# Attention and mixture-of-experts kernel: score stacks copied from SBUF to SBUF, and TensorE's side products in smaller pieces

## The chip, the cores and the metric

One NeuronCore of a Trainium2 chip runs the whole kernel. The metric is the time of one execution in microseconds (us) on the device.

## What is computed

The input is `x` of shape 16 x 512 x 256 (batch, sequence, width) in fp32. Two blocks follow each other, both wrapped in a layer norm before and after and a residual sum:

```python
# attention block: 16 heads of 16
qkv = einsum('bsh,oh->bso', layernorm(y) * gamma + beta, W_qkv) + b_qkv   # y = layernorm(x)
scores = q @ k^T / sqrt(16);  probs = softmax(scores);  ctx = probs @ v
att = y + ctx @ W_out^T + b_out
x = x + layernorm(att)
# expert block: 8 experts, 2 chosen per token by a router
out = sum over the 2 chosen experts of w * down(silu(gate(t)) * up(t))    # t = layernorm(x)
x = x + layernorm(out)
```

The change touches the attention block alone.

## The kernel before

**Number format.** Products run in fp32r on operands split into a high and a low part: `split3` makes a product from three (hi x hi, hi x lo, lo x hi). For the scores the three parts are stacked on top of each other: a head has 16 dimensions, so q = (hi, hi, lo) and k = (hi, lo, hi) stand on 48 partitions, and one matmul with 48 rows gives the exact product. These stacks are the tiles `q_st` and `k_st`. They hold four groups `g` of four heads; one half of the partitions (from 0 or from 64, index `a`) holds one head of a pair, and a slot (of `SLOTS` = 2) holds a pair.

**Two score products.** Softmax needs the row maximum. So every score block is computed twice: once as `sm` (128 queries x 512 keys, VectorE takes its maximum into `mx`), and, two groups later, transposed as `stp` with two more stack rows that subtract the maximum; ScalarE takes the exponential of `stp` into `probs`. The maxima come into the stack by `mt` (a transpose on TensorE), `max_rows` on SyncE (a DMA into the DRAM tensor `mt_d`, a wait for its landing, two DMAs from there into `q_st`).

**The schedule.** Work runs in iterations `b`, one for each of the 16 batch rows, each of 16 steps `s`; step `s` belongs to group `g = s // 4` and has four turns `r`. In each turn TensorE makes one `sm` (of the group two ahead, `ga = (g + 2) % 4`) and one `stp`. There are two PSUM banks for `sm` and two for `stp`, so an `sm` waits until VectorE's maximum of two turns earlier is done. After turn 1 come 8 records of the context product `cacc` (`context_part`). The iterations are software pipelined: in iteration `b` the projections of `b + 1` and the output work of `b - 1` and `b - 2` are made beside the score products. Which is made where stands in a hand-written table, `USES`: step, kind, index, lag. The kinds are `zt` (transposes of the normed input), `qk` and `v` (projections), `mt`, `cx`, `cn`, `xt`, `ct` (transposes and small products), `out` (output projection) and `lg` (router logits). Each use runs in one piece; the uses of a step come after turn 3 (`TURN["pe"]` is 3 for all). They share the three PSUM banks `misc`, in rotation. ScalarE and VectorE have tables `extras` of their own by step, with turns from `TURN` (1, 1, 1 for ScalarE; 1, 2, 3 for VectorE). On VectorE `stats1`, `stats3` and `lna` are spread over the turns, one of four tiles in each; `y`, `stats4` and `xn2` run as four instructions behind each other.

**The stacks.** A projection `qk` i (i = 0, 1 are q and k of the head pairs of groups 0 and 1; i = 2, 3 those of groups 2 and 3) goes from PSUM into `qk_hi` (ScalarE) and `qk_lo` (VectorE). `write_qk` on SyncE then writes it to the DRAM tensor `qk_d` (12 DMAs of 64 x 512 for two projections), and `stack` waits until all of them have landed and reads a group back into `q_st` and `k_st` (4 DMAs of 48 x 1024). All of it stands in one queue, SyncE's, in this order within an iteration: `max_rows` 1, `stack` 3, `write_qk` of projections 0 and 1 and `stack` 0 of the next batch row, `max_rows` 2, `stack` 1, `max_rows` 3, `write_qk` of 2 and 3 and `stack` 2, `max_rows` 0, a DMA of zeros. A stack can only be overwritten when the `stp` products of its old content are done (`st_full`). TensorE waits for a stack (`stack_in`) at turn 0 of the step that begins a group, and for the maxima (`m_in`) at the same place.

Of the kernel before, what the change touches and what calls it, by code (L numbers as in the profile page):

```python
# [5 lines left out]
F32 = mybir.dt.float32  # L6
# [20 lines left out]
def split3(pe, out, stat_hi, stat_lo, mov_hi, mov_lo):  # L27
# [3 lines left out]
    for c in range(n):  # L31
# [17 lines left out]
def prepare_weights(nc, W, x, w_qkv, b_qkv, w_out, b_out, gamma, beta, xn2_d, table_d, sum_d, cleared):  # L49
# [193 lines left out]
    (6, "out", 0, -1),  # L243
    (7, "out", 1, -1),
    (8, "mt", 3, 0), (8, "xt", 1, -2),
    (9, "cx", 1, 0),
    (10, "qk", 2, 1),
    (11, "qk", 3, 1),
    (12, "mt", 0, 1), (12, "lg", 0, -2),
    (13, "cx", 2, 0), (13, "ct", 0, -3),  # L250
    (14, "v", 0, 1),
# [5 lines left out]
BY_TILE = ("stats1", "stats3", "stats4", "y", "lna", "xn2")  # L257
SPREAD = ("stats1", "stats3", "lna")
CONTEXT_AT = 1
STACK = 4 * 16  # L260
WRITES = 12 * 16
LOADED = (2 * 9 + 4) * 16

TURN = {"pe": (3, 3, 3), "act": (1, 1, 1), "dve": (1, 2, 3)}


def turn_of(engine, kind, n):

    return 3 if kind == "ctx" else TURN[engine][n]


BANK = {(kind, i): n % NB for n, (_, kind, i, _) in enumerate(USES)}


def attention(nc, W, R, x, y_d, x2_d, xn2_d, table_d, sum_d, qk_d, mt_d, wm_d, router, w_src, w_max, cleared):
# [6 lines left out]
    with ExitStack() as ctx:  # L282
# [66 lines left out]
        qk_w = [sem(f"qk_w{c}") for c in range(2)]  # L349
# [54 lines left out]
        with nc.Block() as block:  # L404
            @block.sync
            def _(sp):
                sp.dma_start(wr[:], router.rearrange("(c p) e -> p c e", p=P)).then_inc(wr_in, 16)

                def write_qk(i, c, k):

                    wait(sp, free["qk"], 4 * i + 2 * c + k + 1)
                    carry(sp, sp_passed)
                    if k == 0:
                        wait(sp, stack_in[2 * c], STACK * i)
                        wait(sp, stack_in[2 * c + 1], STACK * i)
                    for r, src in enumerate((qk_hi, qk_lo, qk_hi) if k else (qk_hi, qk_hi, qk_lo)):
                        for a in range(2):
                            sp.dma_start(qk_d[k, c, a, r], src[a * HALF:(a + 1) * HALF, 2 * c + k, :].bitcast(F32)).then_inc(qk_w[c], 16)
# [1146 lines left out]
```

## Time and profile before

| | |
|---|---|
| median of 3 runs | 2123.08 us (2119.1 to 2123.99) |
| the profiled execution, its own time | 2131.73 us |
| its span, first to last instruction | 2130.2 us |
| TensorE, busy share | 82% |
| VectorE | 63% |
| ScalarE | 49% |
| GpSimd | 41% |
| mean granted TensorE clock | 0.869 of full speed |
| the same, four windows of 100 us from 600 us on | 0.93, 0.93, 0.88, 0.93 |

The attention iterations fill the time from about 45 to 1,320 us; the expert block follows. Busy shares over the whole span mix both. An iteration is a quarter-by-quarter repetition, so one row by time from the middle of the run stands for its 15 neighbours. `PEld` is the load of TensorE's stationary operand, which runs beside the products. `SPq` is SyncE's queue: its row for a DMA gives the time that the queue is held to issue it, not the transfer.

### The profile page before, as it was taken

The numbers are of one execution on the slowest core, as the hardware profiler recorded it, in microseconds if no ns is written. First come the engines' busy times: TensorE is split into PE (matmuls) and PEld (weight loads), VectorE is DVE, ScalarE is ACT, GpSimd is POOL, SyncE is SP. The second block draws the span as 40 slices with busy tenths as digits, with TensorE's granted clock in tenths as the row PEclk, the third lists the DMA queues.
The fourth block names the chain that finished last, engine by engine and source line by source line (L and its number), as shares of the span: only waits on it lengthen the run. The fifth ranks groups of instructions, "written<-read, shape, count | busy, mean of one in ns | idle before, by whom it ended". The sixth has DMA issues, their size and how long they took to land. (4 is left out here: it accounts for less than half of the span.)

```text
span 2130.2 us, 40526 instructions
## 1 busy us (share of the span) xinstructions
PE 1736.4 (82%) x11404; PEld 1083.6 (51%) x11404; DVE 1344.9 (63%) x2818; ACT 1043.4 (49%) x1877; POOL 872.0 (41%) x1104
## 2 busy tenths in 40 slices
PE   2678888988989889988999888512999899999940
PEld 1333344444444444444444444312888788888840
DVE  5566978887888887888888777541333233333328
ACT  1145556566566655656656556421444344444425
POOL 3001111233333423423423313463666566666648
PEclk9578889899999998989989889555999999999975
DMA  5445644545456455455554453432588676667648
GB/s 161 128 116 161 182 136 117 153 117 144 121 130 160 103 135 149 112 132 144 124 141 115 107 129 117 139 109 41 101 162 163 108 103 105 100 99 103 105 84 272
DMA packets 247661, 273.13 MB, mean 128 GB/s; under 512 B 121905, under 2 KB 185393, under 8 KB 247409
## 3 DMA queue, kind: packets, MB, share of 16 engines
q1 hardware_dynamic: 177024, 154.81, 31.0%
q0 software_dynamic: 45040, 87.33, 19.2%
q10 hardware_dynamic: 25472, 29.36, 4.3%
q8 instruction: 75, 1.23, 0.2%
q14 instruction: 50, 0.40, 0.1%
HBM read 138.91 MB, written 113.87 MB: 119 GB/s over the span
## 5 line engine op out<-in xcount | busy, mean ns | idle before, releaser
L811 ACT ACTIVATE probs<-stp 128x512 f32<-128x512 f32 x1024 | 573.2, 598 | 525.9 <-PE stp L709 520.0
L1031 DVE TENSOR_REDUCE a_mx<-sm 128x1 f32<-128x512 f32 x1024 | 680.9, 683 | 224.4 <-PE sm L701 221.4
L701 PE MATMUL sm<-k_st,q_st 48*128 48x512 f32 x1024 | 476.4, 519 | 115.0 <-DVE a_mx L1031 74.8
L709 PE MATMUL stp<-q_st,k_st 50*128 50x512 f32 x1024 | 464.5, 519 | 28.4 <-DMA q_st<-mt_d 26.0
L701 PEld LDWEIGHTS sm<-k_st,q_st 48*128 48x128 f32 x1024 | 190.3, 206 | 484.9 <-DVE a_mx L1031 298.2
L679 PE MATMUL cacc<-probs,v_aug 128*32 128x512 f32 x2048 | 311.4, 684 | 1.3 <-ACT probs L811 1.2
L1362 DVE SCALAR_TENSOR_TENSOR e_h<-ps_u,u_scale,e_sg 128x512 f32<-128x512 f32 x142 | 106.6, 751 | 309.8 <-PE ps_u L1282 308.0
L1252 POOL DMA_INDIRECT sum_d<-e_yw,e_pair x142 | 226.6, 1596 | 178.7 <-ACT e_yw L1336 143.4
L709 PEld LDWEIGHTS stp<-q_st,k_st 50*128 50x128 f32 x1024 | 184.7, 204 | 48.3 <-issue 20.0
L1280 PE MATMUL ps_g<-e_x_t,we_hi 128*128 128x256 f16 x568 | 156.3, 275 | 57.6 <-DMA e_x_t<-e_xg 57.3
L1325 ACT ACTIVATE e_sg<-ps_g,g_scale 128x512 f32<-128x512 f32 x142 | 97.5, 687 | 196.1 <-PE ps_g L1282 189.8
L492 POOL TENSOR_SCALAR a_rs<-a_st 128x4 f32<-128x4 f32 x48 | 11.8, 246 | 437.2 <-DVE a_st L828 437.2
L1241 POOL DMA_INDIRECT e_xg<-xn_d,e_pair x142 | 141.4, 996 | 52.2 <-issue 43.0
L1281 PE MATMUL ps_g<-e_x_t,we_hi 128*128 128x256 f16 x568 | 156.1, 275 | 0.0
L1282 PE MATMUL ps_g<-e_x_t,we_lo 128*128 128x256 f16 x568 | 156.0, 275 | 0.0
L1282 PE MATMUL ps_u<-e_x_t,we_lo 128*128 128x256 f16 x568 | 156.0, 275 | 0.0
L1281 PE MATMUL ps_u<-e_x_t,we_hi 128*128 128x256 f16 x568 | 156.0, 275 | 0.0
L1280 PE MATMUL ps_u<-e_x_t,we_hi 128*128 128x256 f16 x568 | 156.0, 275 | 0.0
L1293 PE MATMUL ps_y<-we_hi,e_h_t 128*128 x568 | 154.8, 273 | 0.7 <-DVE e_h_t L1367 0.7
L1294 PE MATMUL ps_y<-we_hi,e_h_t 128*128 x568 | 154.8, 273 | 0.0
L1295 PE MATMUL ps_y<-we_lo,e_h_t 128*128 x568 | 154.8, 273 | 0.0
L533 POOL DMA_INDIRECT table_d<-pay,a_row_i x128 | 129.9, 1015 | 47.7 <-issue 34.1
(199 smaller groups left out, 3004.0 us busy)
## 6 DMA issues: line engine op xcount, KB each, us to landing
qk_d<-qk_hi SPq DMA_DIRECT2D x256, 128.0 KB, 2.4
q_st<-qk_d SPq DMA_DIRECT2D x128, 192.0 KB, 3.4
k_st<-qk_d SPq DMA_DIRECT2D x128, 192.0 KB, 4.4
qk_d<-qk_lo SPq DMA_DIRECT2D x128, 128.0 KB, 3.8
y_d<-a_y POOLq DMA_DIRECT2D x16, 512.0 KB, 4.5
a_xp<-in_L_attn_hidden_states POOLq DMA_DIRECT2D x16, 512.0 KB, 7.8
a_yp<-y_d POOLq DMA_DIRECT2D x16, 512.0 KB, 8.8
sum_d<-zeros SPq DMA_DIRECT2D x16, 512.0 KB, 3.9
```

What stands on the lines that cost most here:

```text
L679: last = te.matmul(cacc[32 * h:32 * h + 32, :], v_aug[:, jq, HG * gq + h, :], probs[:, jq % 2, h, :], start=(jq == 0), stop=(jq == 3), ski ...
L701: te.matmul(sm[r % 2][:], q_st[at:at + KR, ga, slot, t * P:(t + 1) * P], k_st[at:at + KR, ga, slot, :], start=True, stop=True).then_inc(sm ...
L709: te.matmul(stp[r % 2][:], k_st[at:at + KM, g, r // 2, j * P:(j + 1) * P], q_st[at:at + KM, g, r // 2, :], start=True, stop=True).then_inc ...
L811: sc.activation(probs[:, j % 2, r, :], stp[r % 2][:], ACT.Exp, scale=HD ** -0.5).then_inc(exp_done, 1)
L1031: ve.reduce_max(mx[:, ga % 2, row:row + 1], sm[r % 2][:], AX_X).then_inc(max_done[r % 2], 1)
L1252: pool.indirect_dma_start(sum_d, bass.IndirectOffsetOnAxis(ap=pair[:, k, s, 2:3], axis=0), yw[:, k % 4, s, :], None, compute_op=ALU.add).t ...
L1280: te.matmul(out, weight("hi", e, at, P), x_hi, start=(c == 0), stop=False)
L1281: te.matmul(out, weight("hi", e, at, P), x_lo, start=False, stop=False)
L1282: last = te.matmul(out, weight("lo", e, at, P), x_hi, start=False, stop=(c == 1))
L1293: te.matmul(out, hh_, weight("hi", e, at, 256), start=(c == 0), stop=False)
L1294: te.matmul(out, hl_, weight("hi", e, at, 256), start=False, stop=False)
L1295: last = te.matmul(out, hh_, weight("lo", e, at, 256), start=False, stop=(c == 3))
```

## The change

1. `write_qk` and the tensor `qk_d` are gone. `stack` now copies straight from `qk_hi` and `qk_lo` into `q_st` and `k_st`, for each head and each of the three parts by itself: 16 partitions x 512 (every fourth partition of the source), 24 DMAs for a group instead of 4, and 96 for an iteration instead of 24 + 16. ScalarE, before it overwrites `qk_hi`, waits for the stacks instead of the writes.
2. Each entry of `USES` has a tuple of turns, and a use with two turns runs as two pieces (`split3` by chunks of the contraction for `qk`, by halves of the tokens for `v` and `out`). Other uses are placed at turn 0, 2 or 3. `v` 1 moves from step 0 to step 15 of the iteration before.
3. ScalarE's and VectorE's tables name step and turn; `y`, `stats4`, `xn2` and ScalarE's `z` run one tile in each turn.

```diff
-def split3(pe, out, stat_hi, stat_lo, mov_hi, mov_lo):
+def split3(pe, out, stat_hi, stat_lo, mov_hi, mov_lo, chunks=(0, 1)):
-    for c in range(n):
+    for c in chunks:
...
 USES = [
-    (0, "mt", 1, 0), (0, "v", 1, 0), (0, "zt", 0, 1),
-    (1, "cx", 3, -1), (1, "zt", 1, 1),
-    (2, "qk", 0, 1),
-    (3, "qk", 1, 1), (3, "cn", 0, -1),
+    (0, "mt", 1, 0, (2,)), (0, "zt", 0, 1, (3,)),
+    (1, "zt", 1, 1, (0,)), (1, "cx", 3, -1, (2,)),
+    (2, "qk", 0, 1, (0, 2)),
+    (3, "qk", 1, 1, (0, 2)), (3, "cn", 0, -1, (3,)),
...
-STACK = 4 * 16
-WRITES = 12 * 16
+STACK = 24 * 16
...
                 def stack(i, g, old):
                     c = g // 2
-                    wait(sp, qk_w[c], WRITES * (i + 1))
-                    carry(sp, sp_passed)
-                    wait(sp, st_full, old)
-                    for k, st_ in enumerate((q_st, k_st)):
+                    for k, (st_, parts) in enumerate(((q_st, (qk_hi, qk_hi, qk_lo)), (k_st, (qk_hi, qk_lo, qk_hi)))):
+                        wait(sp, free["qk"], 4 * i + 2 * c + k + 1)
+                        carry(sp, sp_passed)
+                        wait(sp, st_full, old)
                         for a in range(2):
-                            src = qk_d[k, c, a].rearrange("r (d s) n -> (r d) (s n)", s=4)[:, g % 2 * 1024:(g % 2 + 1) * 1024]
-                            sp.dma_start(st_[a * HALF:a * HALF + KR, g, :, :].rearrange("p s n -> p (s n)").bitcast(F32), src).then_inc(stack_in[g], 16)
+                            for slot in range(SLOTS):
+                                head = a * HALF + SLOTS * (g % 2) + slot
+                                for r, src in enumerate(parts):
+                                    at = a * HALF + r * HD
+                                    sp.dma_start(st_[at:at + HD, g, slot, :].bitcast(F32),
+                                                 src[head:(a + 1) * HALF:4, 2 * c + k, :].bitcast(F32)).then_inc(stack_in[g], 16)
...
                     elif kind == "qk":
-                        wait(pe, free["zt"], 2 * (d + 1))
+                        wait(pe, free["zt"], 2 * d + piece + 1)
...
+                for at, kind, i, lag, slots in USES:
+                    if at == s and r in slots and there(b, lag):
+                        use(b, kind, i, b + lag, slots.index(r), len(slots))
```

**The order on TensorE, step 10.** The rows begin with the context product of step 10 of the first whole iteration; `misc<-z_hi,wq_hi` and the two rows like it are one chunk of projection `qk` 2. Before:

```order
L679 MATMUL cacc<-probs,v_aug 32x512 x4
L701 MATMUL sm<-k_st,q_st 128x512
L709 MATMUL stp<-q_st,k_st 128x512
L701 MATMUL sm<-k_st,q_st 128x512
L709 MATMUL stp<-q_st,k_st 128x512
L32 MATMUL misc<-z_hi,wq_hi 128x512
L33 MATMUL misc<-z_lo,wq_hi 128x512
L34 MATMUL misc<-z_hi,wq_lo 128x512
L32 MATMUL misc<-z_hi,wq_hi 128x512
L33 MATMUL misc<-z_lo,wq_hi 128x512
L34 MATMUL misc<-z_hi,wq_lo 128x512
L701 MATMUL sm<-k_st,q_st 128x512
```

Now, from turn 0 of the same step:

```order
L680 MATMUL sm<-k_st,q_st 128x512
L688 MATMUL stp<-q_st,k_st 128x512
L32 MATMUL misc<-z_hi,wq_hi 128x512
L33 MATMUL misc<-z_lo,wq_hi 128x512
L34 MATMUL misc<-z_hi,wq_lo 128x512
L680 MATMUL sm<-k_st,q_st 128x512
L688 MATMUL stp<-q_st,k_st 128x512
L659 MATMUL cacc<-probs,v_aug 32x512 x4
L680 MATMUL sm<-k_st,q_st 128x512
L688 MATMUL stp<-q_st,k_st 128x512
L32 MATMUL misc<-z_hi,wq_hi 128x512
L33 MATMUL misc<-z_lo,wq_hi 128x512
```

The block of six products behind turn 3 has become two of three, behind turns 0 and 2; the blocks of `v`, `out` and `lg` are halved in the same way.

**The order on SyncE, from the write of the projections 0 and 1 to the maxima of group 2.** `qk_d<-qk_hi` and `qk_d<-qk_lo` are `write_qk`, the next two rows `stack` 0, the last two `max_rows` 2. Before:

```order
L418 DMA qk_d<-qk_hi 64x512 x4
L418 DMA qk_d<-qk_lo 64x512 x2
L418 DMA qk_d<-qk_hi 64x512 x2
L418 DMA qk_d<-qk_lo 64x512 x2
L418 DMA qk_d<-qk_hi 64x512 x2
L429 DMA q_st<-qk_d 48x1024 x2
L429 DMA k_st<-qk_d 48x1024 x2
L435 DMA mt_d<-a_mt 16x2x128
L438 DMA q_st<-mt_d 2x1024 x2
```

Now (the first six rows of a stack; the pattern of two from `qk_hi` and one from `qk_lo` runs on to 12 for `q_st`, and 12 more follow for `k_st`, before `max_rows`):

```order
L410 DMA q_st<-qk_hi 16x512 x2
L410 DMA q_st<-qk_lo 16x512
L410 DMA q_st<-qk_hi 16x512 x2
L410 DMA q_st<-qk_lo 16x512
L410 DMA q_st<-qk_hi 16x512 x2
L410 DMA q_st<-qk_lo 16x512
```

Twelve writes and four reads, with a landing between them, have become 24 copies without one; `max_rows` stands behind them in the same queue as before.

## Rows read from the trace of the kernel before

**Rows 1.** Sum of 5 us windows from 600 to 1,000 us, busy us by engine.

```profile
sum 400.00, PE 360.54 PEld 179.81 DVE 334.22 ACT 244.57 POOL 138.84; mean PE 4.51 PEld 2.25 DVE 4.18 ACT 3.06 POOL 1.74
```

**Rows 2.** Waits, 600 to 1,000 us: engine, line, awaited: us, times, longest.

```profile
DVE a_mx L1031 <- PE sm L701: 56.6, 67, 2.5
...
PE sm L701 <- DVE a_mx L1031: 22.7, 45, 1.4
```

**Rows 3.** VectorE by time, one iteration: start, us, line, operation [idle before, whom awaited].

```profile
620.23 0.69 DVE L1031 TENSOR_REDUCE a_mx<-sm 128x1 f32<-128x512 f32 x1 [1.31 <-PE sm L701]
...
631.47 0.69 DVE L1031 TENSOR_REDUCE a_mx<-sm 128x1 f32<-128x512 f32 x1 [0.86 <-PE sm L701]
...
638.93 1.38 DVE L831 TENSOR_SCALAR a_y<-xa,a_st,a_rs 128x256 f32<-128x256 f32 x4
...
653.40 1.29 DVE L1031 TENSOR_REDUCE a_mx<-sm 128x1 f32<-128x512 f32 x2 [2.00 <-PE sm L701]
...
661.21 0.69 DVE L1031 TENSOR_REDUCE a_mx<-sm 128x1 f32<-128x512 f32 x1 [0.99 <-PE sm L701]
...
670.49 0.69 DVE L1031 TENSOR_REDUCE a_mx<-sm 128x1 f32<-128x512 f32 x1 [1.48 <-PE sm L701]
```

**Rows 4.** TensorE by time, from step 8 of one iteration to step 8 of the next.

```profile
617.40 0.50 PE L701 MATMUL sm<-k_st,q_st 48*128 48x512 f32 x1 [0.23 <-DMA k_st<-qk_d]
619.48 0.61 PE L709 MATMUL stp<-q_st,k_st 50*128 50x512 f32 x2 [1.58 <-DMA q_st<-mt_d]
...
629.35 0.50 PE L32 MATMUL misc<-z_hi,wq_hi 128*128 128x512 f32 x1
...
630.94 0.49 PE L701 MATMUL sm<-k_st,q_st 48*128 48x512 f32 x1
...
650.33 0.58 PE L32 MATMUL misc<-wq_hi,z_hi 128*128 128x256 f32 x1
...
655.81 0.50 PE L701 MATMUL sm<-k_st,q_st 48*128 48x512 f32 x1 [0.49 <-DVE a_mx L1031]
...
656.51 0.49 PE L701 MATMUL sm<-k_st,q_st 48*128 48x512 f32 x1
...
674.46 0.49 PE L701 MATMUL sm<-k_st,q_st 48*128 48x512 f32 x1
...
692.94 0.49 PE L701 MATMUL sm<-k_st,q_st 48*128 48x512 f32 x1 [0.49 <-DMA k_st<-qk_d]
```

**Rows 5.** SyncE's queue by time, steps 3 to 8: start, us of issuing.

```profile
598.06 2.40 SPq L418 DMA_DIRECT2D qk_d<-qk_hi  x4
...
612.48 0.90 SPq L429 DMA_DIRECT2D k_st<-qk_d  x2
613.55 0.32 SPq L435 DMA_DIRECT2D mt_d<-a_mt  x1
617.56 0.53 SPq L438 DMA_DIRECT2D q_st<-mt_d  x2
```

**Rows 6.** SyncE's queue by time, step 1 of the next iteration.

```profile
663.20 0.33 SPq L435 DMA_DIRECT2D mt_d<-a_mt  x1
664.67 0.53 SPq L438 DMA_DIRECT2D q_st<-mt_d  x2
```

**Rows 7.** Issues by tile (ns min/median/max, first and last start), one by time.

```profile
L435 SPq DMA_DIRECT2D mt_d<-a_mt x64: 315/316/1702, 97.0 to 1316.5; - x64
L99 SPq DMA_DIRECT2D wq_in<-in_L_attn_W_qkv x8: 585/595/707, 1.5 to 6.1; - x8
1.54 5.16 SPq L99 DMA_DIRECT2D wq_in<-in_L_attn_W_qkv  x8
```

**Rows 8.** One window of 5 us: busy us by engine, granted clock, DMA.

```profile
695.00:700.00 5.00, 4.98 (x24) 2.22 (x24) 2.93 (x6) 2.88 (x6) 1.67 (x4) 0.68 0.66 148
```

**Rows 9.** Waits of the first two 100 us.

```profile
PE sm L701 <- DMA k_st<-qk_d: 17.4, 1, 17.4
...
PE sm L701 <- DMA k_st<-qk_d: 9.8, 3, 7.0
```

More of the change, by code:

```diff
@@ L256, with attention @@
 NB = 3
-BY_TILE = ("stats1", "stats3", "stats4", "y", "lna", "xn2")
-SPREAD = ("stats1", "stats3", "lna")
 CONTEXT_AT = 1
-STACK = 4 * 16
-WRITES = 12 * 16
+STACK = 24 * 16
 LOADED = (2 * 9 + 4) * 16
[L264 to L275, printed above, removed]
+BANK = {(kind, i): n % NB for n, (_, kind, i, _, _) in enumerate(USES)}
+def attention(nc, W, R, x, y_d, x2_d, xn2_d, table_d, sum_d, mt_d, wm_d, router, w_src, w_max, cleared):
     B = x.shape[0]
@@ L612, in turn, with use @@
                     return last
-                def use(b, kind, i, d):
-                    bank = bank_for(b, kind, i)
+                def use(b, kind, i, d, piece, pieces):
+                    bank = bank_for(b, kind, i) if piece == 0 else misc[BANK[kind, i]]
                     if kind == "zt":
@@ L654, in use @@
                     elif kind == "lg":
-                        wait(pe, free["xt"], 2 * (d + 1))
-                        for t in range(4):
+                        if piece == 0:
+                            wait(pe, free["xt"], 2 * (d + 1))
+                        for t in range(2 * piece, 2 * piece + 2):
                             for c in range(2):
@@ L664, in use @@
                         last = te.matmul(bank[:, 32:64], W["ones"][:], pairs, start=True, stop=True)
-                    last.then_inc(full[kind], 1)
+                    if piece == pieces - 1:
+                        last.then_inc(full[kind], 1)
                 def context_part(b, s):
@@ L684, in beside @@
                 def beside(b, s, r):
-                    uses = [u for u in USES if u[0] == s]
-                    for n, (_, kind, i, lag) in enumerate(uses):
-                        if r == turn_of("pe", kind, n) and there(b, lag):
-                            use(b, kind, i, b + lag)
+                    for at, kind, i, lag, slots in USES:
+                        if at == s and r in slots and there(b, lag):
+                            use(b, kind, i, b + lag, slots.index(r), len(slots))
                 def body(b):
@@ L968, in _ @@
                 extras = {
[6 rows of a table removed]
-                }
[5 rows of a table added]
+                }
+                spread = {0: ("xn2", 0, -2), 7: ("stats1", 0, 2), 9: ("stats3", 0, -1), 11: ("lna", 0, -1),
+                          12: ("y", 0, 2), 13: ("stats4", 0, -1)}
                 def partial_max():
```

108 lines of the change are left out of this document (46 added, 62 removed), and 21 rows, old and new, of tables (USES, extras).

## The prediction

> **What bounds the kernel now.** I read the busy shares by time first. Over the whole span TensorE leads, but that mixes the expert block in, so I took 400 us from the middle of the attention iterations [rows 1]: TensorE is busy 360.5 us, VectorE 334.2, ScalarE 244.6. TensorE's figure overstates its need, since an `sm` and an `stp` that follow each other run side by side: in the order by time a turn's pair advances the engine by about 0.33 us, not by two times 0.5. VectorE's is a true serial load. Neither is full, so I went to the waits [rows 2]: VectorE waits 56.6 us for `sm` products, and TensorE's products wait 22.7 us for VectorE's maxima. Two engines that wait for each other through two banks: the bound is their hand-off, and what it loses is VectorE's idle time, 400 - 334.2 = 65.8 us.
>
> The length of an iteration: `mt_d` is written four times in each, 64 times from 97.0 to 1316.5 us [rows 7], so 63 quarters take 1219.5 us and an iteration takes 77.4 us, with 15.75 of them between. VectorE's load is 334.2 / 400 x 77.4 = 64.7 us of it and its idle time 12.7 us. No reordering alone takes an iteration below 64.7.
>
> VectorE by time then shows where it idles in one iteration [rows 3]. The five longest gaps that I can attribute are 1.31 us at step 8, 0.86 behind the block of `qk` 2, 2.00 behind `v` 0, 0.99 behind `mt` 1, `v` 1 and `zt` 0 together, and 1.48 behind `qk` 0: 6.64 us. Four of them follow a long block of side products, during which no `sm` is made and VectorE runs dry of its two banks. The first has another cause, which TensorE by time gives [rows 4]: at step 8 the stack came 0.23 us late and the maxima `mt_d` 1.58 us late. SyncE's queue explains it [rows 5]: the writes of projections begin at 598.06, the last read of the stack is issued at 612.48, and only then can `max_rows` 2 go, at 613.55; it waits 4.0 us for its own landing and issues the last DMA at 617.56, when TensorE is already there.
>
> **The change, part by part, per iteration.**
>
> *Smaller pieces.* A `qk` block is 630.94 - 629.35 = 1.59 us [rows 4], a half 0.79. Taken from the gaps of rows 3: 0.86 - 0.79 leaves 0.07; `v` 0's block starts at 650.33 [rows 4] and the `sm` behind it ends at 653.40, when VectorE takes it [rows 3]; without the 0.5 of that `sm` the block is about 2.55 us (it ran at the lower clock), and half of it leaves 2.00 - 1.27 = 0.73; the block with `v` 1 loses 1.5 us of products, more than its gap of 0.99, and leaves 0; `qk` 0's gap contained a wait for the second `z_lo`, which its first piece no longer needs, and leaves 0. So 0.86 + 2.00 + 0.99 + 1.48 = 5.33 become 0.80: minus 4.5 us.
>
> *The price of the new places.* In a plain turn the second `sm` comes 0.70 us after the first (656.51 against 655.81, [rows 4]), of which 0.33 are the pair: 0.37 are free at turn 0. A piece of 0.70 overruns that by 0.33, a transpose of four (0.53) by about 0.15. Six halves (`qk` 0 to 3, `out` 0 and 1) and six others stand at turn 0: 6 x 0.33 + 6 x 0.15 = 2.9 us if VectorE is never behind, 0 if it always is. It has side work in most steps, so I take the middle, plus 1.5; bounds 0 and 2.9.
>
> *VectorE's lumps.* `y` is 1.38 us in one piece [rows 3], and `stats4` and `xn2` are alike; a maximum behind them is late by that, and TensorE's 22.7 us of waiting [rows 2], 4.4 per iteration, is made of such. Spread by tile (0.35 each) they fit between two maxima. I take minus 1.0; bounds 0 and minus 3 x (1.38 - 0.35) = minus 3.1. The total work of ScalarE and VectorE is unchanged. ScalarE's `z` by tile and its other moves I cost at nothing: it is busy 244.6 of 400 us and idles the rest behind `stp`; if that cover went, `z` is four times 0.5 us.
>
> *The stack without DRAM.* Removed: 24 writes at 0.60 us each (2.40 for four, rows 5), their landing, and 16 reads. Added: 96 copies of 16 x 512. The trace has no such copy. The nearest in shape is `mt_d`'s, also 16 partitions, 0.316 us; the other near one is the load of the weights into every fourth partition, 16 x 4 x 256, 8 issues in 5.16 us, 0.645 each [rows 7]. The first moves two runs per partition, the second four, the new one a single run, so I take the first plus a gap of 0.04: 0.36 us, 8.6 us for a stack; bounds 0.30 and 0.645. Then for step 8: a stack starts when the old one is free, about when step 4 starts. Twenty-four copies end at 8.6, `mt_d` lands by 12.6 (4.0 us, rows 5), its two DMAs are out at 13.1 and landed by 15 to 16. Steps 4 to 7 take 692.94 - 674.46 = 18.5 us now [rows 4] and about 17 after the change. The wait of 1.58 is gone, with the 0.23: VectorE's gap of 1.31 at step 8 goes, minus 1.3.
>
> What is late next is `stack` 3. It stands behind `max_rows` 1, so behind a maximum that is ready only in step 1, 7.4 us after the iteration began (663.20, rows 6, against 655.81); with `v` 1 moved away I put that at 5.5. In this quiet stretch `mt_d` lands in 1.5 us [rows 6], so the copies start at 7.5, end at 16.1 and land at about 18. Step 4 needs them at about 17.1 (it began 674.46 - 655.81 = 18.7 us after the iteration did, rows 4, and the moved `v` 1 takes 1.5 off). That costs 0 to 1.5 us on TensorE's path, and `sm`, `stp` and the context product all queue behind it. I take plus 0.5.
>
> *Banks.* The order of uses over the three `misc` banks changes, but each use still finds its bank emptied by work that stands at least two turns before it; the tightest is `xt` 0 behind `cn` 0's evacuation. Nothing for it.
>
> The sum per iteration: -4.5 + 1.5 - 1.0 - 1.3 + 0.5 = **-4.8 us**, 72.6 instead of 77.4, with VectorE at 64.7 / 72.6 = 89%. Times 15.75: -75.6 us.
>
> *The start.* The first stack is waited for 17.4 us and later ones 9.8 us in the second hundred [rows 9]. The first now needs 12 copies for k (4.3 us) and a landing of 2 behind its projection instead of six writes (3.7), a landing (4), reads (1.7) and a landing (4.4): 6.3 for 13.8, minus 7.5. Of the second I count 1.5: together -9. The end and the expert block are untouched.
>
> In all -84.6 us. The profiled execution took 2131.7 us, 8.6 above the median of the runs, so from its own time 2047, and on the scale of the median 2123.1 - 84.6 = **2038 us**.
>
> **A rule against the change.** In the present trace landings dominate a DMA and are paid once for a stack, since all of a stack's reads are in flight together [rows 5]; by this the 24 copies cost 8.6 us of issuing and one landing, and the sum above stands. The Trainium skill ("DMA: Bandwidth & Descriptors", section "Bandwidth", the measured table) says to batch DMAs to 1 MiB and calls transfers under 64 KB descriptor-dominated; a copy here is 32 KB. It gives 0.95 us for 64 KB; were each copy to hold the queue so long, the estimate from that page is 91 us of copies per iteration, and the kernel would be several hundred us slower. No row here shows a small DMA holding the queue that long.
>
> **The rivals.**
>
> *Issue is dear (0.645 each).* SyncE's queue then holds 96 x 0.645 = 61.9 us, and four `max_rows` of 2.0 (663.20 to 665.2, rows 6) to 4.5 us (613.55 to 618.1, rows 5), say 12, and 0.4 for the zeros: 74.3 us, all behind each other, plus about a microsecond of uncovered landings. An iteration becomes 75.5, 1.9 less than now: -30 - 9 gives about 2084. For it: the same stride of four partitions. Against it: four times the pieces and a DRAM source.
>
> *Slower: each small DMA has a fixed price above the point where the queue is the bound.* The place is SyncE's queue in every step that begins a group; it decides from (77.4 - 12.4) / 96 = 0.68 us per copy. The longest of the eight weight loads is 0.707 [rows 7]: 67.9 + 12.4 = 80.3, plus 1 of landings, is 3.9 more than now, +61 - 9: about 2175. Against it: that is a maximum of eight, and its median is 0.595. The rule quoted above points this way.
>
> *The clock stays up.* After the stop at step 8 of the next iteration the granted clock is 0.68 over 5 us [rows 8], the lower of the two levels (1.2 GHz) for a part of them, and the steps behind it are longer. Without this stop and with fewer gaps some of these stretches go. The mean clock of the middle 400 us, 0.92, puts about a sixth of that time at the lower level; half of it given back is some 6 us per iteration at half speed, of which VectorE's load hides all but about 1.5: another -25, about 2013. The Trainium skill ("TensorE: Matmul & The Clock Gate", section "HAM oscillation") has idle gaps re-throttle the engine; by that rule the gain would be this one.
>
> *It only moves the waits.* If VectorE is not dry but merely late, halving a block changes nothing: each overrun at turn 0 (2.9) eats the gains, and stack 3 is 1.5 late. Then -4.5 + 2.9 - 0 - 1.3 + 1.5 is -1.4; with a gap left behind every half it is about 0: 2115 to 2125, no change.
>
> **Chances and range.** Forecast 0.50, clock 0.14, dear issue 0.18, waits only moved 0.06, slower 0.12. A measurement of this kernel can tell about 0.3% (6 us) from no change. Faster by more than that: 0.82; within: 0.06; slower: 0.12. The range takes in the clock case and the dear issue with their spread: all bounds at their good end give -4.5 + 0 - 3.1 - 1.3 + 0 = -8.9 per iteration, 1974, which I don't expect together; 2000 to 2105 holds 0.82. The likeliest case alone is 2010 to 2065.
>
> **What the changed profile would show.** Right: an iteration (63 quarters of `mt_d`) near 72.6 us; VectorE's wait for `sm` near 35 of 400 us instead of 56.6, with no single gap of 2 us; no TensorE wait on `mt_d` at step 8; a copy's issue near 0.36 us; a small wait for `k_st` at step 4. Wrong: issues of 0.5 us and more, with waits of TensorE for `k_st` or `mt_d` at every group; VectorE's wait for `sm` as before, with more and shorter gaps; TensorE's wait for the maxima well above 22.7.

## The result, and the profile after

| | before | after |
|---|---|---|
| median | 2121.09 us (4 runs, 2112.35 to 2123.99) | 2386.64 us (4 runs, 2378.8 to 2397.32) |
| ratio | | 1.1271, 95% interval 1.1219 to 1.1322 |
| the profiled execution | 2131.73 us | 2378.8 us |
| mean granted TensorE clock | 0.869 | 0.806 |

The kernel is 266 us slower; 2038 had been forecast, and the range ended at 2105. Here and below, an execution more than 1.5% above the fastest of its kernel is left out of the median (one of e1 and one of f2). The row that answers to the first of [rows 7] gives the length of an iteration.

Issues by tile: duration in ns (min/median/max), first and last start in us.

```profile
L417 SPq DMA_DIRECT2D mt_d<-a_mt x64: 320/520/579, 92.8 to 1565.3; - x64
```

(1565.3 - 92.8) x 4 / 63 = 93.5 us instead of 77.4: 16.1 more, times 15.75 is 253 us. The start gave 4 us back (92.8 against 97.0), and the two profiled executions are 247 us apart. So the loss lies in every iteration. Where in it, the waits say.

Waits, 600 to 1,000 us, the kernel after (answers to [rows 2]): us in total, times, longest.

```profile
DVE a_mx L1016 <- PE sm L680: 123.9, 97, 11.8
PE sm L680 <- DMA k_st<-qk_hi: 47.1, 4, 12.2
PE stp L688 <- DMA q_st<-mt_d: 5.7, 4, 1.7
PE sm L680 <- DVE a_mx L1016: 4.2, 12, 0.4
```

VectorE's wait for scores has doubled (56.6 before), and a new row stands under it: four waits for the stack `k_st` of 11.3 to 12.2 us, one in each iteration. TensorE's wait for VectorE, 22.7 before, is down to 4.2. The sum of the windows (answers to [rows 1]) says that neither engine is nearer to full:

```profile
sum 400.00, PE 342.13 PEld 157.59 DVE 272.54 ACT 197.60 POOL 108.42; mean PE 342.13 PEld 157.59 DVE 272.54 ACT 197.60 POOL 108.42
```

The queue of SyncE by time shows how one of the four waits comes about (answers to [rows 5] and [rows 6]). The rows begin with the end of the iteration before; the copies up to 775.15 are `stack` 3, those from 776.03 on are `stack` 0.

```profile
742.00 0.53 SPq L420 DMA_DIRECT2D q_st<-mt_d  x2
742.75 0.42 SPq L459 DMA_DIRECT2D sum_d<-zeros  x1
757.99 0.33 SPq L417 DMA_DIRECT2D mt_d<-a_mt  x1
759.68 0.53 SPq L420 DMA_DIRECT2D q_st<-mt_d  x2
760.48 1.15 SPq L410 DMA_DIRECT2D q_st<-qk_hi  x2
761.68 0.58 SPq L410 DMA_DIRECT2D q_st<-qk_lo  x1
762.30 1.22 SPq L410 DMA_DIRECT2D q_st<-qk_hi  x2
...
774.52 0.59 SPq L410 DMA_DIRECT2D k_st<-qk_lo  x1
775.15 0.59 SPq L410 DMA_DIRECT2D k_st<-qk_hi  x1
776.03 1.12 SPq L410 DMA_DIRECT2D q_st<-qk_hi  x2
...
790.83 0.59 SPq L410 DMA_DIRECT2D k_st<-qk_hi  x1
791.65 0.41 SPq L417 DMA_DIRECT2D mt_d<-a_mt  x1
```

And TensorE, from the beginning of the iteration, and VectorE at the same place:

```profile
752.46 0.50 PE L680 MATMUL sm<-k_st,q_st 48*128 48x512 f32 x1
...
768.82 0.66 PE L589 MATMUL misc<-ident,a_cn 128*128 128x128 f32 x4
781.71 0.79 PE L680 MATMUL sm<-k_st,q_st 48*128 48x512 f32 x1 [12.23 <-DMA k_st<-qk_hi]
```

```profile
782.54 0.69 DVE L1016 TENSOR_REDUCE a_mx<-sm 128x1 f32<-128x512 f32 x1 [11.79 <-PE sm L680]
```

Read together: the queue is empty from 743.2 to 758.0, 15 us, because the next thing in it is `max_rows` 1, which waits for the transposed maxima that VectorE copies out in step 1. Then 24 copies take 760.48 to 775.74, 0.64 us each. TensorE had wanted the stack at 769.5. So 6.3 us of its 12.2 go by before the last copy is even issued, and 6.0 until it has landed (4.5 to 4.6 in the other three iterations of the 400 us), at a moment when GpSimd's transfers of 512 KB are under way too (a copy's median from issue to landing is 1.9 us, the longest 6.6). Then `stack` 0 holds the queue for another 15 us. The queue stands idle once more in each iteration, ahead of `stack` 1, whose old content is still being read: 8.3 us in the iteration before this one, 9.4 in this. Over the 400 us the queue waits 53.3 us for VectorE's copies of the maxima, 52.4 for `stp` products and 20.1 for the landings of `mt_d`.

The durations of the new copies over the whole run:

```profile
L410 SPq DMA_DIRECT2D q_st<-qk_hi x512: 492/589/1831, 44.3 to 1527.7; - x171
L410 SPq DMA_DIRECT2D k_st<-qk_lo x256: 574/589/1517, 52.5 to 1535.5; - x128
```

The forecast had 0.36 us with its gap, and 0.645 as the upper bound.

### The profile page after: what moved, and what is told of

Same layout as the page of the kernel before. It is cut to its first block and busy times, and to the rows that moved or that the text cites. A ratio compares the mean times of both kernels' runs of the same rounds, so it can differ in the third digit from the quotient of the medians.

```text
span 2377.3 us, 41382 instructions
## 1 busy us (share of the span) xinstructions
PE 1904.0 (80%) x11404; PEld 1121.2 (47%) x11404; DVE 1362.6 (57%) x2818; ACT 1055.3 (44%) x1877; POOL 872.7 (37%) x1104
## 5 line engine op out<-in xcount | busy, mean ns | idle before, releaser
L1016 DVE TENSOR_REDUCE a_mx<-sm 128x1 f32<-128x512 f32 x1024 | 689.6, 686 | 481.8 <-PE sm L680 475.9
L794 ACT ACTIVATE probs<-stp 128x512 f32<-128x512 f32 x1024 | 599.8, 599 | 767.3 <-PE stp L688 759.8
L680 PE MATMUL sm<-k_st,q_st 48*128 48x512 f32 x1024 | 552.4, 570 | 219.3 <-DMA k_st<-qk_hi 182.7
L688 PE MATMUL stp<-q_st,k_st 50*128 50x512 f32 x1024 | 551.4, 570 | 30.9 <-DMA q_st<-mt_d 24.1
L680 PEld LDWEIGHTS sm<-k_st,q_st 48*128 48x128 f32 x1024 | 210.2, 216 | 660.5 <-issue 405.4
L659 PE MATMUL cacc<-probs,v_aug 128*32 128x512 f32 x2048 | 350.5, 764 | 1.3 <-ACT probs L794 1.2
L688 PEld LDWEIGHTS stp<-q_st,k_st 50*128 50x128 f32 x1024 | 208.6, 215 | 51.8 <-issue 26.2
```

The lines of the kernel that those rows point to most:

```text
L659: last = te.matmul(cacc[32 * h:32 * h + 32, :], v_aug[:, jq, HG * gq + h, :], probs[:, jq % 2, h, :], start=(jq == 0), stop=(jq == 3), ski ...
L680: te.matmul(sm[r % 2][:], q_st[at:at + KR, ga, slot, t * P:(t + 1) * P], k_st[at:at + KR, ga, slot, :], start=True, stop=True).then_inc(sm ...
L688: te.matmul(stp[r % 2][:], k_st[at:at + KM, g, r // 2, j * P:(j + 1) * P], q_st[at:at + KM, g, r // 2, :], start=True, stop=True).then_inc ...
L794: sc.activation(probs[:, j % 2, r, :], stp[r % 2][:], ACT.Exp, scale=HD ** -0.5).then_inc(exp_done, 1)
L1016: ve.reduce_max(mx[:, ga % 2, row:row + 1], sm[r % 2][:], AX_X).then_inc(max_done[r % 2], 1)
```

## The experiments

Twelve kernels that undo one part, do one part alone, or measure one thing, and two more that do so on top of the best of them. "Iteration" is 63 quarters of `mt_d`, as above; before, it is 77.4 us. It is read from the profiled execution alone, which in g3 and g4 took 17 and 24 us more than the median. The ratios are to the kernel before on the same chip (2118.2 to 2123.3 us). Only those of e1, e2, e3, f1, g1 and g4 lie more than 2% from 1; the smaller ones are read by their intervals.

| run | what it is | median us | ratio, 95% interval | iteration |
|---|---|---|---|---|
| e1 | the change with stacks by DRAM | 2186.38 | 1.0294, 1.0216 to 1.0372 | 81.8 |
| e2 | before with the 24 copies | 2253.3 | 1.0623, 1.0563 to 1.0683 | 86.3 |
| e3 | the change, stack 3 first | 2222.27 | 1.0471, 1.0401 to 1.0541 | 83.4 |
| e6 | issue times by shape | 2147.58, one run | | |
| f1 | e1 with whole blocks | 2250.56 | 1.063, 1.0573 to 1.0687 | 85.0 |
| f2 | before, tiles spread | 2148.43 | 1.0111, 1.0079 to 1.0144 | 79.1 |
| f3 | before, maxima 2 ahead of stack 0 | **2095.85** | 0.9869, 0.9837 to 0.9901 | 75.4 |
| f5 | e2, stack 3 first | 2120.04 | 0.9985, 0.9957 to 1.0012 | 77.1 |
| g1 | e1, turn 3 for turn 2 | 2177.48 | 1.0276, 1.0234 to 1.0319 | 80.8 |
| g2 | before, blocks halved | 2147.73 | 1.0133, 1.0105 to 1.0161 | 78.4 |
| g3 | f3 with g2 | 2123.84 | 0.9994, 0.9968 to 1.0019 | 77.9 |
| g4 | before, blocks behind turn 2 | 2247.03 | 1.0595, 1.0567 to 1.0624 | 86.1 |
| h1 | f3, `v` 1 moved | 2094.34 | 0.9873, 0.9821 to 0.9926 | 75.4 |
| h2 | f2 without `y` | 2116.0 | 0.9968, 0.9934 to 1.0002 | 77.0 |

### The two halves of the change apart

**e1, the pieces only.** The change's tables and pieces, with `write_qk` and the read-back from `qk_d` as before.

```diff
-                    for k, (st_, parts) in enumerate(((q_st, (qk_hi, qk_hi, qk_lo)), (k_st, (qk_hi, qk_lo, qk_hi)))):
+                    wait(sp, qk_w[c], WRITES * (i + 1))
```

> The kernel after, but with the stacks through DRAM as before (write_qk, qk_d, 4 reads a stack) and in the old place of the queue. Theory A: the whole loss is SyncE's queue, which 96 copies of 0.63 us fill, and the smaller pieces are a gain by themselves: an iteration of 72 to 75 us, 2040 to 2090 in all, VectorE's wait for sm near 35 to 45 of 400 us. Rival B: the pieces themselves cost (each overruns TensorE's slack at turn 0): 2125 or more, with TensorE's waits and VectorE's as many and shorter. Rival C: they only move waits: 2110 to 2125.

Slower by 2.9%, 4.4 us an iteration: the part that was to bring most of the gain loses by itself. VectorE's wait for `sm` is longer and in more pieces, and it is busy for less of the 400 us (319.6 instead of 334.2):

```profile
DVE a_mx L1028 <- PE sm L693: 77.2, 91, 2.4
PE sm L693 <- DVE a_mx L1028: 13.8, 25, 1.2
```

TensorE by time, a half block of `qk` in this kernel at the full clock, shows what a block costs beyond its products:

```profile
657.90 0.50 PE L693 MATMUL sm<-k_st,q_st 48*128 48x512 f32 x1
657.90 0.50 PE L701 MATMUL stp<-q_st,k_st 50*128 50x512 f32 x1
658.33 0.50 PE L32 MATMUL misc<-z_hi,wq_hi 128*128 128x512 f32 x1
658.66 0.39 PE L33 MATMUL misc<-z_lo,wq_hi 128*128 128x512 f32 x1
658.89 0.39 PE L34 MATMUL misc<-z_hi,wq_lo 128*128 128x512 f32 x1
659.21 0.50 PE L693 MATMUL sm<-k_st,q_st 48*128 48x512 f32 x1
```

Pair to block takes 0.43 us, where pair to pair takes 0.33; the first product of the block 0.33 and the last 0.32, where one in the middle takes 0.23. That is 0.1 + 0.1 + 0.09 = 0.3 us for this block, and I take it for every block, however short: an estimate of 0.3 us of TensorE for each cut. An estimate of a half from products alone (0.79) leaves this out: the row shows 659.21 - 658.33 = 0.88, and 0.10 ahead of it.

**e2, the stacks only.** The kernel before, with the 24 copies for a stack in the order of the change.

```diff
-                    for k, st_ in enumerate((q_st, k_st)):
...
+                                    sp.dma_start(st_[at:at + HD, g, slot, :].bitcast(F32),
+                                                 src[head:(a + 1) * HALF:4, 2 * c + k, :].bitcast(F32)).then_inc(stack_in[g], 16)
```

> The kernel before, with only the stacks changed to 24 copies from SBUF to SBUF; tables and pieces as before. Theory A: it holds the whole loss, and lacks the pieces' gain only where the queue does not hide it: 2380 to 2440. Rival B (the pieces carry a part of the loss): clearly below 2386, 2200 to 2350. If the copies alone were harmless: 2100 to 2130.

Slower by 6.2%, with the same single wait in each iteration:

```profile
PE sm L688 <- DMA k_st<-qk_hi: 42.4, 4, 10.7
```

8.9 us an iteration from the copies by themselves, 4.4 from the pieces by themselves, 16.1 for both: they are worse together by 2.8, and the stack is up to 10.7 us late here against 12.2 in the change.

### Price or place

**e3, stack 3 first.** The change with one exchange in SyncE's program.

```diff
-                        max_rows(b, 1, n + 1)
                         stack(b, 3, 64 * b)
+                        max_rows(b, 1, n + 1)
```

> The kernel after, with one exchange in SyncE's queue: stack 3 is issued ahead of max_rows 1, which waits for a maximum of step 0. Theory D: the loss comes from the order: the queue stands idle for 15 us behind max_rows 1 and then issues stack 3 and stack 0 behind each other while TensorE waits for stack 3; with the exchange the queue's own load (96 x 0.63 + four max_rows of 2.3 = 70 us) is hidden but for the ends: an iteration of 76 to 82 us instead of 93.5, 2110 to 2210 in all. Theory E: the number of copies is the loss wherever they stand, since each group has its 15 us of issuing and its landing in one chain: 2340 or more.

10.1 of the 16.1 us come back by this exchange. The kernel is still 12 us above the range of theory D, and its iteration is 1.6 longer than e1's. TensorE's waits for `q_st<-mt_d`, the maxima, are 14.7 us in the 400 here against 8.1 in e1, which is 1.4 us an iteration. The row of waits for `k_st` falls from 47.1 to:

```profile
PE sm L680 <- DMA k_st<-qk_hi: 2.5, 2, 1.3
```

**f5, the same exchange without the pieces.**

```diff
-                        max_rows(b, 1, n + 1)
                         stack(b, 3, 64 * b)
+                        max_rows(b, 1, n + 1)
...
-                    if there(b, 1):
...
                         stack(b + 1, 0, 16 * (n + 1))
```

> The kernel before, with the stacks by 24 copies from SBUF to SBUF and stack 3 issued ahead of max_rows 1. Theory D+F: with this order the queue hides the copies but for 1 to 2 us an iteration (the third kernel stood 1.6 us per iteration above the first), so 2120 to 2150, where the same copies in the old order take 2253. If the copies cost by their number wherever they stand: 2200 or more.

0.9985, the lower end of what was expected: with `stack` 3 in the empty 15 us, the 96 copies cost nothing measurable and bring nothing. So a copy of 0.59 us isn't too dear for this kernel; 24 of them behind a wait are.

**e6, the price by itself.** The kernel before with series of DMAs on SyncE's queue ahead of everything, nothing else under way; each of the seven series from SBUF to SBUF has four DMAs, of 16 x 512 side by side, 16 x 512 with stride 4, 16 x 128, 2 x 512, 32 x 512, 64 x 512 and 128 x 512. The timed total includes the series.

```diff
+                series([(m_dst[n * 16:(n + 1) * 16, 0:512], m_src[n:64:4, 0:512]) for n in range(4)])
+                series([(m_dst[n * 2:(n + 1) * 2, 0:512], m_src[n * 2:(n + 1) * 2, 0:512]) for n in range(4)])
...
```

> The kernel before, with eleven series of four DMAs each added at its start on SyncE's queue, nothing else in flight, a wait for landing behind each series: it measures how long one issue holds the queue by shape. (1) 64x512 SBUF to DRAM, (2) 16x512 SBUF to DRAM, (3) 48x1024 DRAM to SBUF, (4) 16x512 DRAM to SBUF, (5) 16x512 SBUF to SBUF, (6) the same from every fourth partition, (7) 16x128, (8) 2x512, (9) 32x512, (10) 64x512, (11) 128x512, all SBUF to SBUF. If the stride makes the price, (6) is 0.59 and (5) is 0.3 to 0.4. If the bytes or rows make it, (7) and (8) are far below (11). If it is a fixed price of an issue behind another, (5) to (11) are all near 0.6, the first of each series 0.45 to 0.5. The whole runs some 50 us longer than the kernel before by its longer start.

Issues by tile, ns (min/median/max); `m_dst<-m_src` is SBUF to SBUF, `m_dst<-m_d` DRAM to SBUF (48 x 1024 and 16 x 512), `m_d<-m_src` SBUF to DRAM (64 x 512 and 16 x 512).

```profile
L132 SPq DMA_DIRECT2D m_dst<-m_src x28: 485/590/684, 37.7 to 62.5; - x28
L132 SPq DMA_DIRECT2D m_dst<-m_d x8: 302/421/425, 29.6 to 35.9; - x8
L132 SPq DMA_DIRECT2D m_d<-m_src x8: 349/463/602, 22.3 to 27.9; - x8
```

Seven shapes from 4 KB to 256 KB lie within 485 to 684 ns, and the stride makes no difference (16 x 512 side by side 589 to 599 ns, with stride 4 512 to 592): issuing from SBUF to SBUF has a fixed price of 0.59 us here. From SBUF to DRAM the shape does count, 0.42 for 16 x 512 and 0.60 for 64 x 512. The first DMA of a series with one end in DRAM takes 0.30 to 0.51 us, less than those behind it. The row of 0.316, `mt_d`'s, was such a first one: in the kernel after, where it stands behind copies, the same DMA has a median of 0.520. The two forecasts of 0.316 by shape and of 0.645 by stride both named the wrong cause; the second had nearly the right number.

### What the pieces do

**g2, halves only.** The kernel before, with `qk`, `v`, `out` and `lg` halved to turns 0 and 3.

```diff
-    (2, "qk", 0, 1),
+    (2, "qk", 0, 1, (0, 3)),
...
-    (14, "v", 0, 1),
+    (14, "v", 0, 1, (0, 3)),
```

> The kernel before, with only qk, v, out and lg halved: the first half moves to turn 0 of the same step, the second stays at turn 3; all other places, ScalarE and VectorE as before. Theory H (halving is good and turn 0 is a fair place; what costs in the change is turn 2 and the moved tables): the prediction's first two terms, minus 4.5 plus 1.5 to 2.9: 2070 to 2100. Theory F (each further block costs 0.2 to 0.3 us in switches, more at the lower clock): 9 blocks more, plus 2 to 3 us an iteration less what the halving saves: 2110 to 2160.

```profile
DVE a_mx L1032 <- PE sm L702: 54.5, 85, 2.2
```

Slower by 1.3%, 1.0 us an iteration. VectorE's wait is about as long as before (56.6) but made of 85 pieces instead of 67: the gaps were cut up and not closed. Nine more cuts at 0.3 would be 2.7 us of TensorE; by this estimate the halves give back 1.7.

**g4, places only.** The kernel before, every block whole, behind turn 2 instead of 3.

```diff
-TURN = {"pe": (3, 3, 3), "act": (1, 1, 1), "dve": (1, 2, 3)}
+TURN = {"pe": (2, 2, 2), "act": (1, 1, 1), "dve": (1, 2, 3)}
```

> The kernel before, with all side blocks of TensorE behind turn 2 instead of turn 3, whole, in the same order; one number changed, the count of blocks stays 15. Theory H: behind turn 2 a block begins when VectorE has one maximum to take, since the context product has just drained it, and behind turn 3 it has two: 0.3 to 0.6 us per block more, plus 4 to 8 us an iteration, 2180 to 2250, VectorE's wait for sm near 100 of 400 us. Theory F alone (only the number of blocks counts): 2115 to 2130.

The largest effect of any single edit on TensorE's side: 6.0%, 8.7 us an iteration in the profiled execution and 8.0 by the ratio. TensorE by time, around the context product and a block of this kernel:

```profile
650.36 1.07 PE L679 MATMUL cacc<-probs,v_aug 128*32 128x512 f32 x8
651.36 0.50 PE L701 MATMUL sm<-k_st,q_st 48*128 48x512 f32 x1
...
653.24 0.79 PE L32 MATMUL misc<-z_hi,wq_hi 128*128 128x512 f32 x1 [1.38 <-DVE z_lo L861]
...
656.09 0.50 PE L701 MATMUL sm<-k_st,q_st 48*128 48x512 f32 x1
656.43 0.39 PE L701 MATMUL sm<-k_st,q_st 48*128 48x512 f32 x1
657.37 0.50 PE L701 MATMUL sm<-k_st,q_st 48*128 48x512 f32 x1 [0.55 <-DVE a_mx L1031]
```

Between context product and block stands one `sm`, so VectorE goes into the block with one maximum in hand (0.69 us). Behind turn 3 it has two, as both banks have been filled. VectorE by time shows both cases. In the kernel before, a block of TensorE's begins at 629.35 [rows 4] and VectorE takes two maxima beside it, then idles 0.86 us [rows 3]:

```profile
629.33 1.28 DVE L1031 TENSOR_REDUCE a_mx<-sm 128x1 f32<-128x512 f32 x2
```

In g4 a block runs from 642.2 to 644.3, and beside it VectorE has one:

```profile
642.84 0.68 DVE L1031 TENSOR_REDUCE a_mx<-sm 128x1 f32<-128x512 f32 x1
644.85 1.29 DVE L1031 TENSOR_REDUCE a_mx<-sm 128x1 f32<-128x512 f32 x2 [1.33 <-PE sm L701]
```

Counted in the two traces over 600 to 1,000 us, for the blocks that keep the next `sm` back by more than 1.2 us from their start: VectorE took two maxima beside 45 of 51 before, and one beside 47 of 53 in g4. Behind the block two `sm` come 0.34 apart, and then TensorE waits for a bank: it makes up nothing, since two banks are all that it can run ahead. VectorE's wait is 87.3 of 400 us, 18.8 an iteration against 11.0: 7.8 more, as much as one maximum of 0.69 for eleven of the fifteen blocks. (The wait for `z_lo` in the row is not it: such waits are 6.9 us in the 400, and 5.7 before.)

**f1, the change's places with whole blocks.** e1 with `qk`, `v`, `out` and `lg` whole, at the later of their two turns.

```diff
-    (2, "qk", 0, 1, (0, 2)),
+    (2, "qk", 0, 1, (2,)),
```

> The pieces-only kernel (stacks through DRAM), with qk, v, out and lg in one block again, at the last of their two turns: same tables of ScalarE and VectorE, same order of uses, 23 blocks beside the score products in an iteration instead of 33 (before the change: 15). Theory F: what the pieces cost is the change of TensorE between the paired half-array score products and full-array products, 0.2 to 0.3 us for each further block (a pair in front of a block takes 0.43 instead of 0.33, the first product of it 0.33 and the last 0.32 instead of 0.23): ten blocks fewer give back 2 to 3 us of the 81.8 per iteration, 2140 to 2160 in all. Rival G: length of a block is what starves VectorE, and the splitting is good, only other parts of the tables are bad: 2190 or more.

2250.56, as g4; e1, with halves, is 2186.38. Theory F had forecast the opposite, a gain from ten blocks fewer. So in the places of the change, where `qk` and `out` stand at turn 2, halving is worth 64 us (50 by the lengths of an iteration, 71 by the ratios), and at turn 3 (g2 against before) it costs 27. The number of blocks alone doesn't decide: halving is a cure for a place that is worse than the one before.

**g1, turn 3 for turn 2.** e1, with the pieces of turn 2 behind turn 3 and their evacuations by ScalarE and VectorE later to match.

```diff
-    (2, "qk", 0, 1, (0, 2)),
+    (2, "qk", 0, 1, (0, 3)),
```

> The pieces-only kernel (2189) with every piece of turn 2 moved to turn 3 (and v's two to turns 0 and 3), and the evacuations of qk and cn one or two turns later, so that no engine waits for a block that has not begun. Theory H: most of the 4.3 us per iteration comes back, 2110 to 2150. If the splitting itself or the other moves of the tables carry the loss: 2170 or more.

2177.48: 9 us less than e1 in the medians and 4 by the ratios, 1.0276 and 1.0294, whose intervals overlap. Theory H, 2110 to 2150, is not borne out: with halves the place matters little, and the loss lies in the splitting and the other moves.

**f2, tiles spread.** The kernel before, with `y`, `stats4`, `xn2` and `z` one tile in each turn.

```diff
-SPREAD = ("stats1", "stats3", "lna")
+SPREAD = BY_TILE
```

> The kernel before, with y, stats4 and xn2 on VectorE and z on ScalarE one tile in each turn of their step, nothing else. The prediction's term: minus 1.0 us per iteration, 2100 to 2107. If the lumps were hidden: 2113 to 2122. If the spreading costs (each tile ahead of a maximum that TensorE waits for): 2125 or more.

Slower by 1.1%, 24 us, and 1.7 us an iteration in the profiled execution. VectorE's groups over 600 to 1,000 us name the instruction, first the kernel before, then f2:

```profile
L831 DVE TENSOR_SCALAR a_y<-xa,a_st,a_rs 128x256 f32<-128x256 f32 x20 | 6.9, 407 | 0.0
```

```profile
L833 DVE TENSOR_SCALAR a_y<-xa,a_st,a_rs 128x256 f32<-128x256 f32 x20 | 17.0, 852 | 0.0
```

By time, in f2, GpSimd and then VectorE:

```profile
642.90 2.37 POOL L580 TENSOR_TENSOR a_x<-a_xp,a_a 128x1024 f32<-128x1024 f32 x1 [7.28 <-DVE a_a L833]
```

```profile
642.60 0.68 DVE L1033 TENSOR_REDUCE a_mx<-sm 128x1 f32<-128x512 f32 x1
643.20 2.22 DVE L833 TENSOR_SCALAR a_y<-xa,a_st,a_rs 128x256 f32<-128x256 f32 x1
645.34 0.68 DVE L1033 TENSOR_REDUCE a_mx<-sm 128x1 f32<-128x512 f32 x1
```

The first tile of `y` starts while GpSimd adds `a_x`, and ends 0.15 us after it: 2.22 us instead of 0.41. In the kernel before `y` starts at 638.93 [rows 3], 0.15 us after the same GpSimd instruction ends:

```profile
636.40 2.38 POOL L580 TENSOR_TENSOR a_x<-a_xp,a_a 128x1024 f32<-128x1024 f32 x1 [7.29 <-DVE a_a L831]
```

The maxima, which read PSUM, run beside it undisturbed there, two of them in 1.28 us:

```profile
636.09 1.28 DVE L1031 TENSOR_REDUCE a_mx<-sm 128x1 f32<-128x512 f32 x2
```

The Trainium skill ("SBUF — State Buffer", section "SBUF: two separate sides") says that VectorE and GpSimd share a pair of ports as an exclusive lock: a GpSimd operation, or a VectorE one in a two-port mode, holds it for the whole instruction and blocks the other. If this tile, read from and written to SBUF, is such an operation, it waits by that rule for the other's end, and this trace agrees: it ended 0.15 us behind GpSimd's.

**h2, f2 without y.** `stats4` and `xn2` spread, `y` in one turn as before.

```diff
-SPREAD = ("stats1", "stats3", "lna")
+SPREAD = ("stats1", "stats3", "lna", "stats4", "xn2")
```

> The kernel before with two of the four VectorE lumps of the change spread over four turns (the normalised tiles xn2 and their statistics), and y left as four tiles in one turn, as before; TensorE's blocks whole and the stacks by DRAM. If the loss of the run with all lumps spread (1.011, 1.7 us an iteration) is y's first tile alone, which took 2.22 us beside a GpSimd operation instead of 0.41, this kernel takes what the one before takes or a little less: 2105 to 2125, about 77.4 us an iteration. If spreading as such costs (the row maximum behind each tile leaves later, turn after turn), about 2150.

2116.0, and `a_y` takes its 6.9 us again. h2 leaves ScalarE's `z` in one turn too, so `y` and `z` were not told apart by a run; but the 1.7 us an iteration that f2 lost are about the 1.8 that `y`'s first tile lost, and I take that as the cause. What the spreading of the other two itself brings is 0.3%, between 0.7% and nothing (the interval ends at 1.0002).

### The stop at step 8

**f3, maxima 2 ahead of stack 0.** The kernel before with one exchange on SyncE.

```diff
-                        stack(b + 1, 0, 16 * (n + 1))
                     if there(b, 0):
                         max_rows(b, 2, n + 2)
+                    if there(b, 1):
+                        stack(b + 1, 0, 16 * (n + 1))
```

> The kernel before, with max_rows 2 issued ahead of stack 0 on SyncE, so that the maxima for step 8 no longer stand behind the projection's landing. If the stop of 1.3 to 1.6 us at step 8 is on the path: 20 to 25 us less, 2093 to 2100, and a higher granted clock behind it. If the reads of stack 0, now behind the landing of mt_d, take its place: 2115 or more, with TensorE waiting for k_st at step 8.

**Faster than both kernels, 0.9869**, 2.0 us an iteration. Groups of the whole run, kernel before and then f3; behind the last bar is the idle time in front of `stp`:

```profile
L709 PE MATMUL stp<-q_st,k_st 50*128 50x512 f32 x1024 | 464.5, 519 | 28.4 <-DMA q_st<-mt_d 26.0 <-ACT probs L811 2.4
```

```profile
L710 PE MATMUL stp<-q_st,k_st 50*128 50x512 f32 x1024 | 456.4, 503 | 5.7 <-DMA q_st<-mt_d 3.4 <-ACT probs L812 2.1
```

26.0 us of waiting for the maxima become 3.4, and the kernel gains 27. The stack that is now second in the queue is later in exchange: TensorE's waits for `k_st` are 5.7 us in the middle 400 instead of 1.5, and 45.6 over the whole run instead of 34.7. So the two waits together are only 12 us shorter. The granted clock is higher too, 0.885 to 0.891 in the six executions against 0.867 to 0.882 in those of the kernel before; what the rest of the 27 us comes from no run shows.

**g3, f3 with g2's halves.** The edits of both.

> max_rows 2 ahead of stack 0 (2096) together with the halves at turns 0 and 3. If both are gains they add: what g2 has against before, less 27 us more; if the split costs, 2096 plus that cost.

2123.84: the halves cost 28 us here, as they cost 27 in g2.

**h1, f3 with `v` 1 moved** from step 0 to step 15, turn 3, as a whole block.

```diff
-    (0, "mt", 1, 0), (0, "v", 1, 0), (0, "zt", 0, 1),
+    (0, "mt", 1, 0), (0, "zt", 0, 1),
...
+    (15, "v", 1, 1),
```

> The kernel with only the second row maximum of step 8 ahead of the stack (2096, 75.4 us an iteration), with v's second block besides moved from step 0 to step 15, turn 3, as the change has it. Of the change's parts this is the one not yet looked at. If a whole block costs the same in either step: 2096, within 0.5%. If step 0's crowding held TensorE up: up to 1 us an iteration less, 2080. If step 15, where VectorE has its tail of the iteration, is the worse place: 2110 or more.

2094.34 against 2095.85: the move neither helps nor hurts.

## Why the prediction was wrong

**The bound** was read rightly: two engines that hand over through two banks, and VectorE's idle time as what is lost. The stop at step 8 was real too: put at -1.3 us an iteration, f3, which removes most of it by another way, gained 2.0.

**The price of a copy.** The step that failed first: "I take the first plus a gap of 0.04: 0.36 us". It is 0.589, 0.64 with its gap. The value was chosen from the nearest row in shape, by a count of runs per partition. e6 shows that between two places in SBUF shape and stride don't matter, and that both ends in SBUF do: 0.59 against 0.42 for 16 x 512 with DRAM at either end. Both rows had DRAM at one end, and the first was that of a DMA issued by itself (0.316 alone, 0.520 behind copies), so neither was the price of this DMA. The upper bound held it only just, and 0.645 came near by luck, from a DRAM load with a stride.

**The place of stack 3.** The step saw this place, and its times around the copies were right: counted from the iteration's start at 752.46, `max_rows` 1 goes at 5.5 (put at 5.5), the copies start at 8.0 (7.5), and TensorE wants the stack at 17.0 (17.1). With 0.64 it would have come out so: 24 copies in 15.3 us, started 9.0 us before TensorE wants them (760.48 and 769.5), a lateness of 6.3 and the landing on top. The step was put at +0.5, with 8.6 us of copies and 9.6 of room. It measured 12.2, half of it issue and half a landing of 6.0 where 2 had been taken. This single wait is the largest loss, and e3 gives 10.1 of the 16.1 us back by moving it.

**The rival "issue is dear".** It had the price (0.645) and was still 300 us off: it summed the queue's load, 74.3 us, and let the iteration take that plus one. "All behind each other" was its wrong word. The queue is idle for 12 to 15 us in an iteration while `max_rows` 1 waits for TensorE and VectorE, and for 8 to 12 more ahead of `stack` 1, and they in turn wait for the queue. Each stands idle for the other, so the times add and don't overlap. The prediction's own signs of being wrong, issues of 0.5 us and more with waits of TensorE for `k_st`, are what the profile shows. The slower rival, 0.68 and more, had the sign by the same wrong sum; f5 shows that the price alone doesn't decide it, since at 0.64 with another order the kernel is level with the one before, at 77.1 us an iteration where the rival's sum had 75.5.

**Smaller pieces: -4.5 + 1.5.** Wrong in sign. Its working took a gap and subtracted half a block from it. In fact each cut costs TensorE about 0.3 us, which no term had, and VectorE mostly has two maxima in hand behind turn 3, which covered up to 1.38 us of a whole block already. Measured alone, halving is +1.0 an iteration (g2). The turn matters more than the length: behind turn 2 whole blocks cost 8.0 to 8.7 (g4), a loss that no step of the prediction looked for, since it costed the new places by TensorE's free time at turn 0 and turn 2 not at all.

**VectorE's lumps: -1.0.** Wrong in sign, +1.7 (f2). "Between two maxima" there was room, but also a GpSimd instruction that `y` had followed by 0.15 us and now met. The other two lumps alone are -0.4 an iteration (h2), not clear of nothing.

**The start: -9.** The first `mt_d` came 4.2 us earlier (92.8 against 97.0).

**Sum.** By the ratios, halves +28 us, spread tiles +24, turn 2 for turn 3 +4: 56, where e1 measures 62; by the medians 27 + 25 + 9 = 61 against 68. g1, with halves, spread tiles and turn 3 in one kernel, is 57 above the kernel before. The parts were measured from different kernels, so they need not add up, and 6 to 7 us are assigned to none. The small uses at turn 0 and the moved tables of ScalarE and VectorE were not run by themselves. The copies and their order are the rest, 11.7 us an iteration (93.5 against e1's 81.8).

**The clock.** The forecast's rival let it stay up; it fell, to 0.78 over the middle 400 us, and it is 0.83 to 0.87 in e1, e3, f1, f2, g1 and g4 as well, where there is no stop of 12 us. In g2 and f3 it is 0.93, before 0.92. In the kernel after it falls within the stop: TensorE idles from 673.9 to 686.1, the granted clock is 0.50, the lower level, from 678 to 698 us, and only then 0.97. The first `sm` behind the next stop, at 781.71, takes 0.79 us instead of 0.50. So a part of that kernel's loss is paid behind the stop. How much of the loss of the other kernels is the lower clock, and how much of the lower clock is a consequence of their many short gaps, no run here separates; that stays open.

## What to carry to other kernels

A queue's load tells nothing while it can stand idle: for every DMA ask what stands ahead of it in the queue, when that is released, and whether the issues behind it still fit before their reader. Ahead of cutting a block into pieces, count what its consumer has in hand when it begins; behind the turn at which the buffers are full a long block may be covered already, and each cut has a price. Ahead of moving work to another turn, look at what the neighbouring engines do at that moment, not only the engine that it runs on.

## What the hardware showed that I had not expected

- An issue on SyncE's queue from SBUF to SBUF holds it for 0.59 us (485 to 684 ns over seven shapes from 4 to 256 KB, strided or not), DRAM to SBUF 0.42, SBUF to DRAM 0.42 (16 x 512) and 0.60 (64 x 512). A copy of 4 KB and one of 256 KB cost the queue the same.
- A VectorE instruction from SBUF to SBUF, 0.41 us, took 2.22 us beside a GpSimd instruction of 2.37 us, while VectorE's reductions from PSUM beside the same instruction kept their 0.68.
- TensorE lost about 0.3 us going from the paired products of 48 and 50 rows to products of 128 rows and back, in the block of e1 read above.
- The last copy of `stack` 3 had landed 4.5 to 6.0 us behind the end of its issue in four iterations of the kernel after, each time beside GpSimd's transfers of 512 KB; the median of these copies from issue to landing is 1.9.
